# Keys and values from one 512-column product, taken out by ScalarE; four patch slices later in the order of a vision tower on one Trainium2 core

**Trace summary.** The page is one execution under the profiler, slowest core; times in us unless marked ns, Lnnn a source line. Parts: engine busy times, 40 slices in busy tenths (PEclk is TensorE's granted clock), DMA queues, the critical chain, the costliest instruction groups (busy, mean ns, idle before and its releaser), DMA issues. The chain is left out here.

```text
span 1647.8 us, 33024 instructions
## 1 busy us (share of the span) xinstructions
PE 1474.3 (89%) x10453; PEld 1420.8 (86%) x10453; DVE 1015.9 (62%) x2493; ACT 882.6 (54%) x3156; POOL 112.4 (7%) x243
## 2 busy tenths in 40 slices
PE   5899999999999999999999999999999998764321
PEld 4799999999999999999999999999999998761220
DVE  6766666656665666665665566566565643585686
ACT  3455555555555555555555555555555554761440
POOL 0000000000000000000000000000000000000000
PEclk9999999999999999999999999999999999757555
DMA  8211111111111111111111111111110000376007
GB/s 202 79 45 45 44 43 43 43 39 40 41 43 43 43 43 43 43 43 43 43 40 40 39 40 39 39 39 40 39 43 10 10 11 11 110 248 249 0 0 313
DMA packets 53094, 99.38 MB, mean 60 GB/s; under 512 B 16704, under 2 KB 35648, under 8 KB 52032
## 3 DMA queue, kind: packets, MB, share of 16 engines
q1 hardware_dynamic: 50768, 96.91, 19.0%
q10 hardware_dynamic: 2288, 2.00, 0.6%
HBM read 73.17 MB, written 25.69 MB: 60 GB/s over the span
## 5 line engine op out<-in xcount | busy, mean ns | idle before, releaser
L620 ACT ACTIVATE ffn<-ffn 128x196 f32<-128x196 f32 x1024 | 329.8, 322 | 220.8 <-PE ffn L511 220.2
L511 PE MATMUL ffn<-x_t_hi,pat_w_hi 128*128 128x392 f32 x1024 | 361.2, 353 | 1.7 <-DVE x_t_lo L783 1.7
L511 PE MATMUL ffn<-x_t_hi,pat_w_lo 128*128 128x392 f32 x1024 | 348.5, 340 | 0.0
L511 PE MATMUL ffn<-x_t_lo,pat_w_hi 128*128 128x392 f32 x1024 | 348.2, 340 | 0.0
L440 PE MATMUL gen<-qkvu_w_hi,h_t_hi 128*98 128x256 f32 x768 | 215.5, 281 | 1.2 <-ACT q_t L578 1.2
L440 PE MATMUL gen<-qkvu_w_hi,h_t_lo 128*98 128x256 f32 x768 | 215.0, 280 | 0.0
L440 PE MATMUL gen<-qkvu_w_lo,h_t_hi 128*98 128x256 f32 x768 | 214.9, 280 | 0.0
L511 PEld LDWEIGHTS ffn<-x_t_hi,pat_w_hi 128*128 128x128 f32 x1024 | 192.8, 188 | 4.1 <-DVE x_t_lo L783 2.0
L620 ACT ACTIVATION_READ_ACCUMULATOR ffn<-ffn 128x1 f32 x1024 | 194.1, 190 | 0.0
L511 PEld LDWEIGHTS ffn<-x_t_lo,pat_w_hi 128*128 128x128 f32 x1024 | 194.0, 189 | 0.0
L511 PEld LDWEIGHTS ffn<-x_t_hi,pat_w_lo 128*128 128x128 f32 x1024 | 192.7, 188 | 0.0
(11 more groups left out here) (209 smaller groups left out, 2735.8 us busy)
## 6 DMA issues: line engine op xcount, KB each, us to landing
raw<-in_x_dram SPq DMA_DIRECT2D x752, 56.0 KB, 2.0
h_dram<-h SPq DMA_DIRECT2D x128, 98.0 KB
process_nat<-ocess_input_weights_dram SPq DMA_DIRECT2D x8, 1024.0 KB, 4.8
process_t<-h_dram SPq DMA_DIRECT2D x8, 896.0 KB, 11.7
out_dram<-process_t SPq DMA_DIRECT2D x8, 896.0 KB, 6.7
h_early<-h_dram SPq DMA_DIRECT2D x4, 896.0 KB, 12.1
out_dram<-h_early SPq DMA_DIRECT2D x4, 896.0 KB, 4.0
pat_nat<-_ffn_input_patterns_dram SPq DMA_DIRECT2D x1, 2048.0 KB, 16.0
```

Of the source, the lines that this page charges most:

```text
L511: last = pe.matmul(fb[f % FFN_BANKS][:, 0:T2], a[:, d, f * P:(f + 1) * P], b[:, d, :], start=n == 0, stop=n == 3 * s.halves - 1)
L620: last = act.activation(cols, cols, ACT.Gelu, accum_out=gelu_sum[:, par, at:at + 1])
```

**Timings so far.**

- median of 3 runs: 1645.15 us (1643.38 to 1646.12)
- profiled execution, its own time: 1649.54 us
- its span, first to last instruction: 1647.8 us
- TensorE's granted clock, mean: 0.933
- busy: PE, DVE, ACT, POOL: 89%, 62%, 54%, 7%

**Task.**

```python
h = patches @ W.T + b + pos                       # 64 x 196 x 256
x = layernorm(h)
q = relu(x @ Wq.T) / 4;  k = relu(x @ Wk.T) / 4   # 16 heads of 16
v = x @ Wv.T;            u = silu(x @ Wu.T)
kv = einsum('bhlk,bhlv->bhkv', k, v)              # no softmax: k^T v first
out = srms_norm(einsum('bhlk,bhkv->bhlv', q, kv)) * u
h = h + out @ Wo.T
acts = gelu(layernorm(h) @ input_patterns.T)      # 2048 patterns
means = acts.mean(axis=1)                         # top 256 of them are routed on
...
```

**Modification.** The product for keys and values is no longer made matrix by matrix, but tile by tile. The columns of Wk and Wv lie side by side in `qkvu`, so one matmul of 512 columns gives keys and values of one tile of 98 tokens; kvu0 and kvu1 are now the two tiles of image 0, kvu3 and kvu4 those of image 1, each 6 matmuls of 512 columns into one bank. The gate products kvu2 and kvu5 stay as they were, 12 matmuls of 256 columns. ACT takes both halves of such a bank out, the keys with Relu and the values with Copy and the factor `rstd_sq`, 98 x 256 each, and waits for `rstd_made` ahead of the first. DVE's two multiplications for the values (L713) are gone. One semaphore, `k_v_made`, takes the place of two. In `ORDER` the slices b2 to b5 move back: b2 from ahead of `turn_g` to behind f8, b3 from ahead of f9 to behind `wo`, b4 from behind `wo` to behind f11, and b5 behind f12.

```diff
-            "kvu0 kvu1 q f0 kvu2 o0 kvu3 f1 kvu4 o1 kvu5 f2 kv o2 f3 f4 heads tok f5 b0 f6 b1 f7 b2 turn_g "
-            "f8 b3 f9 wo b4 f10 norm turn_h f11 b5 f12 f13 f14 turn_x f15 keep").split()]
+            "kvu0 kvu1 q f0 kvu2 o0 kvu3 f1 kvu4 o1 kvu5 f2 kv o2 f3 f4 heads tok f5 b0 f6 b1 f7 turn_g "
+            "f8 b2 f9 wo b3 f10 norm turn_h f11 b4 f12 b5 f13 f14 turn_x f15 keep").split()]
...
                 bank, reader, value = ((2, h_copied, 2 * p + 1), (3, h_copied, 2 * p + 2), (0, q_made, 2 * p + 1),
-                                       (1, q_made, 2 * p + 2), (2, k_made, 2 * p + 1), (3, v_made, 2 * p + 1))[n]
+                                       (1, q_made, 2 * p + 2), (2, k_v_made, 4 * p + 1), (3, k_v_made, 4 * p + 2))[n]
                 pe.wait_ge(reader, value)
-                at = (1 + mat) * D
-                for t in range(2):
+                if part < 2:
+                    products = [(part, gb[bank][0:T, :], slice(D, 3 * D))]
+                else:
+                    products = [(t, gb[bank][0:T, t * D:(t + 1) * D], slice(3 * D, 4 * D)) for t in range(2)]
+                for t, into, cols in products:
...
-                if mat == 0:
+                if part < 2:
                     since(act, kv_done, p)
+                    act.wait_ge(rstd_made, p + 1)
                     act.wait_ge(kvu_done, 6 * p + n + 1)
-                    act.activation(flat(k[:, img]), gb[(2, 1)[img]][0:T, :], ACT.Relu,
-                                   scale=s.head ** -0.5).then_inc(k_made, 1)
-                if mat == 2:
+                    bank, g = gb[((2, 3), (1, 2))[img][part]], 2 * img + part
+                    act.activation(k[:, img, part], bank[0:T, 0:D], ACT.Relu, scale=s.head ** -0.5)
+                    act.activation(v[:, img, part], bank[0:T, D:2 * D], ACT.Copy,
+                                   scale=rstd_sq[:, g:g + 1]).then_inc(k_v_made, 1)
+                else:
...
-                    dve.tensor_tensor(v[:, img], gb[(3, 2)[img]][0:T, :].rearrange("p (t d) -> p t d", t=2),
-                                      rstd_sq[:, 2 * img:2 * img + 2].unsqueeze(2).to_broadcast([T, 2, D]),
-                                      ALU.mult).then_inc(v_made, 1)
```

More of the change, by code:

```diff
@@ L208, in tower @@
         patch_high, h_t_made, h_copied, q_made = sem("patch_high"), sem("h_t_made"), sem("h_copied"), sem("q_made")
-        k_made, tanh_made, squares_made = sem("k_made"), sem("tanh_made"), sem("squares_made")
+        k_v_made, tanh_made, squares_made = sem("k_v_made"), sem("tanh_made"), sem("squares_made")
         g_high, x2_high, gelu_done = sem("g_high"), sem("x2_high"), sem("gelu_done")
@@ L213, in tower @@
         patch_low, h_low, stats_made, moments_made = sem("patch_low"), sem("h_low"), sem("stats_made"), sem("moments_made")
-        v_made, gate_made, kv_masked, head_sq_made = sem("v_made"), sem("gate_made"), sem("kv_masked"), sem("head_sq_made")
+        gate_made, kv_masked, head_sq_made = sem("gate_made"), sem("kv_masked"), sem("head_sq_made")
         heads_gated, g_made, g_low, h2_made = sem("heads_gated"), sem("g_made"), sem("g_low"), sem("h2_made")
@@ L425, in kvu_proj @@
                 p = 2 * i + j
-                img, mat = divmod(n, 3)
+                img, part = divmod(n, 3)
                 if n == 0:
@@ L439, in kvu_proj @@
                         for a, b in passes(*h_ts, *w.qkvu):
-                            last = pe.matmul(gb[bank][0:T, t * D:(t + 1) * D], a[:, d, tok_cols(img, t)],
-                                             b[:, d, at:at + D], start=n == 0, stop=n == 3 * s.halves - 1)
+                            last = pe.matmul(into, a[:, d, tok_cols(img, t)], b[:, d, cols],
+                                             start=n == 0, stop=n == 3 * s.halves - 1)
                             n += 1
@@ L446, in kv_prod @@
                 p = 2 * i + j
-                pe.wait_ge(k_made, 2 * p + 2)
-                pe.wait_ge(v_made, 2 * p + 2)
+                pe.wait_ge(k_v_made, 4 * p + 4)
                 for img in range(PAIR):
@@ L578, in q_relu, with k_and_v_or_tanh @@
                     act.activation(q_t[:, m], gb[m][:, 0:T2], ACT.Relu, scale=s.head ** -0.5).then_inc(q_made, 1)
-            def k_relu_or_tanh(i, j, n):
+            def k_and_v_or_tanh(i, j, n):
                 p = 2 * i + j
-                img, mat = divmod(n, 3)
-                if mat == 0:
+                img, part = divmod(n, 3)
+                if part < 2:
                     since(act, kv_done, p)
+                    act.wait_ge(rstd_made, p + 1)
                     act.wait_ge(kvu_done, 6 * p + n + 1)
-                    act.activation(flat(k[:, img]), gb[(2, 1)[img]][0:T, :], ACT.Relu,
-                                   scale=s.head ** -0.5).then_inc(k_made, 1)
-                if mat == 2:
+                    bank, g = gb[((2, 3), (1, 2))[img][part]], 2 * img + part
[3 more added lines that the diff above has]
+                else:
                     since(act, g_made, 2 * p)
@@ L624, in _ @@
                 "start": start, "pat": weights_high,
-                "b": split_pixels, "tok": tok, "turn_h": copy_h, "q": q_relu, "kvu": k_relu_or_tanh,
+                "b": split_pixels, "tok": tok, "turn_h": copy_h, "q": q_relu, "kvu": k_and_v_or_tanh,
                 "heads": squares, "f": gelu,
@@ L703, in h_moments, with finish_gate @@
                 aggregate(p, 0)
-            def v_or_gate(i, j, n):
+            def finish_gate(i, j, n):
                 p = 2 * i + j
[L707 to L712, removed]
-                    dve.tensor_tensor(v[:, img], gb[(3, 2)[img]][0:T, :].rearrange("p (t d) -> p t d", t=2),
-                                      rstd_sq[:, 2 * img:2 * img + 2].unsqueeze(2).to_broadcast([T, 2, D]),
-                                      ALU.mult).then_inc(v_made, 1)
-                if mat == 2:
+                img, part = divmod(n, 3)
+                if part == 2:
                     dve.wait_ge(tanh_made, 2 * p + img + 1)
@@ L817, in _ @@
                 "start": start, "pat": weights_low,
-                "o": turn_pixels, "b": split_pixels, "tok": tok, "turn_h": h_moments, "kvu": v_or_gate, "kv": mask_kv,
+                "o": turn_pixels, "b": split_pixels, "tok": tok, "turn_h": h_moments, "kvu": finish_gate, "kv": mask_kv,
                 "heads": norm_and_gate, "wo": residual, "norm": normalise, "keep": keep_sums,
```

**After the run.** The kernel now needs 0.83% less time.

| | before | changed |
|---|---|---|
| median, first measurement | 1645.22 us (1643.38 to 1646.12, 4 runs) | 1633.59 us (1631.40 to 1634.92, 4 runs) |
| ratio, with its 95% interval | | 0.9917 [0.9902, 0.9932] |
| median, second measurement | 1646.75 us (1645.67 to 1649.84, 9 runs) | 1632.75 us (1632.26 to 1636.00, 5 runs) |
| ratio, with its 95% interval | | 0.9917 [0.9903, 0.9930] |
| profiled execution / its span | 1649.54 / 1647.8 us | 1632.56 / 1630.8 us |

The kernel is 0.8% faster, 11.6 us by the first pair of medians and 14.0 us by the second; 1634 was predicted. The ratios stand as they were recorded; the medians alone divide to 0.9929 and 0.9915. One run of one experiment (e6_b2_only) took 8125 us, five times as long as every other, and is left out of that median.

The account below looks back on a forecast made before the run. PE was taken to bound the tower, by its own instructions and the little it still waits. Terms -9.0 - 3.1 + 0.7 = -11.4 us take the median 1645.15 to 1633.8 us, rounded to 1634, range 1627 to 1641.

Parts of the forecast that it names:

- Slice b2 behind `turn_g`: Weight loads of `wo` in pairs 1 to 29 stop waiting for `g_t_lo`: 0.31 us each, 9.0 us less.
- The rival that `wo` still waits: `g_t_lo` is still held, so only 2.4 us go and the time is 1642.7 us; chance 0.12.
- The other slices: Moving b3, b4 and b5 later costs nothing, as ACT has idle time and `patch_lo` is wanted most of a pair later.
- 512 columns: Key and value products: 768 times one 512-column matmul replaces two of 256, saving 0.0040 us each, 3.1 us less.
- The line through 256 and 392 columns: Matmul price extended from the two widths in the trace: 0.2308 us for 512 columns, against 0.2348 us for two of 256.
- fixed part: Rival for the key and value matmuls: 10.7 ns per matmul is fixed, so 8.2 us go there, 1628.7 us; chance 0.15.
- 131 ns: Rival: a 512-column matmul takes only 131 ns, 80 us less, 1554 us with the other terms; chance 0.01.
- The reads of the banks: ACT takes on reads of keys and values, 82 us more over the tower, fitting its idle time; cost and DVE's gain nothing.
- the slower rival, ACT as the bound: ACT's four reads ahead of `q` delay kvu2 in every pair; 0.5 us beyond the slack gives 1650 us; chance 0.05.
- Pair 0: First pair: kvu2 1.1 us later, `wo` 0.4 us earlier, together 0.7 us more; `wo`'s clock open by 2.3 us either side.
- The sum: All terms of the forecast together, 11.4 us less, giving 1633.8 us; chance 0.67.

Follow-up runs that it names:

- e6_b2_only: Changed kernel with b3, b4 and b5 back at their old places and only b2 moved: median 1632.90 us, ratio 0.9920 to the kernel before.
- e1_slices: Kernel before with only the new order of the slices b2 to b5: 1637.93 us, ratio 0.9946 to the kernel before.
- e2_product: Changed kernel with the old order of the slices, so the wider product and its reads alone: 1643.11 us, ratio 0.9984 to the kernel before.
- e3_two_256: Changed kernel with each 512-column product made as two of 256 columns in the same bank: 1637.26 us, ratio 0.9945 to the kernel before.
- e4_dve_values: Changed kernel with the values read out by DVE, the keys still by ACT: 1632.71 us, ratio 0.9923 to the kernel before.
- e5_reads_x2: Changed kernel with ACT's reads of image 0's banks done twice, four reads more a pair: 1637.05 us, ratio 0.9936 to the kernel before.
- e5_reads_x3: Changed kernel with ACT's reads of image 0's banks done three times, eight reads more a pair: 1662.60 us, ratio 1.0092 to the kernel before.

**Why the prediction was right, step by step.**

**Slice b2 behind `turn_g`, 9.0 us less: right.** Predicted were 0.31 us in each of 29 pairs; the table has 219 + 87 = 306 ns, 8.9 us. e1_slices gives it with the order alone, e2_product loses it with the order alone. The mechanism is shown too: `g_t_lo` ends 0.35 us before `wo`, and a `wo` that doesn't wait has no slow first matmul. The rival that `wo` still waits is refuted. e2_product, the kernel that keeps the wait, does come near that rival's 1642.7 us (1643.11).

**The other slices, nothing: right** (e6_b2_only).

**512 columns, 3.1 us less: PE's own time was the right place, the size was wrong.** The line through 256 and 392 columns gave 0.2308 us a matmul. Measured are 5493 ns for 24, 0.2289 us, and the kvu products of a pair are 162 ns shorter: 6.7 ns for each pair of matmuls that became one in place of 4.0, and 32 x 0.162 = 5.2 us in place of 3.1. What lies on top of the columns (512 / 2.4 = 213.3 ns) is 15.6 ns, where a line would give 17.5 and a fixed part 10.7. So the truth lay between the line and the fixed part, and the straight line was the wrong way to go beyond the two widths: at 392 columns 14 ns lie on top, and 120 columns more add hardly anything. e3_two_256, with the columns halved again, gives 0.140 us a pair back.

The Trainium skill (TensorE: Matmul & The Clock Gate, section "Wait — 56ns, not 53.3ns?") has a fixed part of some 2.5 ns, by which the product would give 1.9 us; 6.7 ns were saved each time. The 131 ns that the Trainium skill gives on the same page (section "Back-to-back issue gap") do not agree with 228.9 ns either. The 1554 us of that rival count the 3.1 us of the forecast's product a second time; with the other terms alone it would be 1645.15 - 9.0 - 80 + 0.7 = 1557 us.

**The reads of the banks, nothing: right.** The groups have 60.2 + 49.1 - 38.2 = 71.1 us of reads more on ACT, where 82 were expected (the keys' Relu takes 384 ns, not 470), and by the page ACT is 57.8 us busier, since reads in a row overlap. DVE is 44.9 us less busy, 44 were expected. Neither engine's share moved the time: e4_dve_values puts 60 us back on DVE, and the pair stays the same. The slack that decides was read rightly: e5_reads_x2 and e5_reads_x3 put its end between 1.25 and 2.5 us of added reads, around the 0.32 us that ACT still idles and the 1.45 us behind that. So the slower rival, ACT as the bound, is real and makes the kernel 0.9% slower when eight reads are added; the change's own four stay clear of it.

**Pair 0, 0.7 us more: the waits were right, the clock was not covered.** +1.1 for kvu2 and -0.4 for `wo` were predicted, and the waits changed by +0.91 and -0.47. Pair 0 as a whole, from its first query matmul to that of pair 1, took 40.71 us before and 41.30 and 39.62 us with the change, and the difference is the clock. `wo`, which the prediction had as open by 2.3 us to either side, got 0.7 us shorter in one execution and 2.2 us in the other. The stretch of `turn_x` with kvu0 and kvu1 of pair 1, got 1.0 us longer in both, at a granted clock of 0.67 where it was 1.00; the prediction did not think of it. With the waits (kvu2's is 1.95 us in the second execution) these terms add up to +0.8 and -0.9 us, within 0.2 us of the +0.6 and -1.1 measured. The one trace of before can't show whether its `wo` always runs at half the clock.

**The sum.** -8.9 - 5.2 + 0.4 = -13.7 us by the traces, with the clock of pair 0 left out, against -11.4 predicted; the medians have -11.6 and -14.0. That the median fell on the prediction within 0.4 us is partly luck: the terms make 2 us more than it.

**What stays open.** e1_slices and e2_product give 0.258 and 0.145 us a pair, 0.07 less together than the change. The table shows where: in e1_slices the f products take 38 ns and `wo` 20 ns more than in the changed kernel, without a wait, and e5_reads_x2 has the same 51 and 20 ns. So about 0.07 us a pair, 2 us in all, comes and goes with edits that have nothing to do with these products. It is made of single matmuls at fixed places of the pair, which stand 3 to 6 ns further from the next, or closer to it, than in the changed kernel; in the f products from f3 on and in `wo`, e1_slices and e5_reads_x2 differ from it at the same places and by the same amounts within 0.3 ns. I have no cause for it.

**What to carry to other kernels.**

Where one engine is busy without a gap, look for the one wait that repeats in every round, and ask what stands ahead of its releaser in that engine's queue: here a slice that nobody needed for most of a pair, and moving that one step gave two thirds of the gain (306 of 471 ns a pair). How much work another engine can take is read from the slack at the next place where the bound engine wants its result (1.45 us here, and 0.32 us of idle time ahead of it), not from its busy share; work beyond it holds the bound engine up. Wider matmuls save a little each, and the size of it has to be measured at that width.

**What the runs showed of the hardware.**

- The part of a matmul's time beyond its columns at the full clock is neither fixed nor in proportion: 11.0 ns for 256 columns (117.7 - 106.7), 14 ns for 392 in the earlier trace rows (177.6 - 163.3) and 15.8 in the changed kernel's query products (179.17 - 163.33), and 15.6 ns for 512. So from 256 to 392 columns it grows, and from there to 512 hardly. With 64 weight columns in place of 98 it is 2 ns more. At half the clock it isn't there: in pair 1 of the changed kernel eight 512-column matmuls started from 73.03 to 76.02, (76.02 - 73.03) / 7 = 0.427 us, which is 512 columns at 1.2 GHz.

```profile
73.00:76.30 3.30, 3.30 (x9) 2.25 (x8) 3.15 (x10) 0.51 (x2) 1.83 (x5) 0.50 0.03 10
...
73.03 0.63 PE L443 MATMUL gen<-qkvu_w_lo,h_t_hi 128*98 128x512 f32 x1
...
76.02 0.55 PE L443 MATMUL gen<-qkvu_w_hi,h_t_lo 128*98 128x512 f32 x1
```

- How far one matmul stands from the next belongs to its place in the loop. Of the changed kernel's 24 places of 512-column matmuls 14 have 226 or 227 ns and the others 229 to 235, and each place has the same value within 1 ns in all of pairs 1 to 29, and in both executions. The mean of 228.9 ns hides that.
- Two reads of a bank on ACT, whose rows say 0.39 and 0.47 us, take 0.63 us from their start to the start of the next two when nothing stands between them, not 0.86: a price by adding rows is too high by a third.
